# Layer 0's groups 4 to 7 as split half-precision products inside layer 1, state-space coefficients on GpSimd, last stores on three queues

### Which function is being tuned?

```
# x: (32, 32, 512)
x = x + einsum('bct,bcd->bdt', x, W0[cond])                       # layer 0: one of 16 32x32 matrices a sequence
x = x + x @ W1.T + b1 + 2 * (x @ A[slot]) @ B[slot]               # layer 1: 512x512, and a rank-16 pair a sequence
logits = x @ Wr.T + 5 * one_hot(lang)                             # layer 2: 512x512, 8 experts of rank 16
topw, topi = top_k(logits, 2); gates = scatter(softmax(topw))
x = x + x @ W2.T + 2 * sum_e gates_e * (x @ A2_e.T) @ B2_e.T
A = -exp(log_A_real) + 1j * A_imag;  dtA = A * exp(log_dt)        # layer 3: state-space convolution over time
Cs = C * (exp(dtA) - 1) / A                                       # 32 heads x 64 states
K = 2 * real(einsum('hn,hnl->hl', Cs, exp(dtA * arange(512))))
u = x * mask;  x = x + (causal_conv(u, K) + u * D) * mask
```

### What was edited?

Layer 0 keeps its float32 path for groups 0 to 3. For groups 4 to 7 ScalarE and VectorE split the input and the block-diagonal matrix into high and low float16 parts (`x0_high`, `x0_low`, and `w016`), and TensorE computes the transposed result at once in 12 products of 128 x 128 by 128 columns a group (`layer0_split`): there is no copy of the natural result and no transposition. Two of these groups stand behind each of layer 1's units (0, 0) and (1, 0). Unit (0, 0) takes its high products first, so that it can start ahead of the low parts. Unit (0, 1) is put ahead of the low-rank product of `la`. The state-space coefficients from the exponential series on move from VectorE to GpSimd, in 33 operations, nearly all of which wait for the one before. Tile 6's first two stores move from SyncE's queue to ScalarE's, and the very last store from ScalarE's to GpSimd's.

```diff
         for k in range(KC):
             add_unit(("w1t", k), 4 + k)
+        for g in range(NF):
+            add_unit(("x1n", g), g % 2)
         for g in range(NG0):
-            add_unit(("x1n", g), g % 2)
             add_unit(("l0", g), 2 + g % 4)
...
-            for t in range(NT - 1):
+            for t in range(NT - 2):
                 sp.wait_ge(out_ready, t + 1)
...
+            G = nc.gpsimd
+            pool.wait_ge(s4_reduced, 1)
+            r, q = lane_of(5), lane_of(6)
+            p2, rate = small_i[:, 1, 0:N].bitcast(F32), small[:, 2, 0:N]
+            em1, e1, inv = lane_of(7), lane_of(12), lane_of(15)
+            for n in range(EXP_TERMS - 1, 0, -1):
+                link(G.tensor_scalar(q, q, 1.0 / math.factorial(n), None, ALU.add))
+                link(G.tensor_tensor(q, q, r, ALU.mult))
+            link(G.tensor_tensor(em1, q, p2, ALU.mult))
+            link(G.tensor_tensor(e1, em1, p2, ALU.add))
+            link(G.tensor_scalar(p2, p2, -1.0, None, ALU.add))
+            link(G.tensor_tensor(em1, em1, p2, ALU.add))
+            pool.wait_ge(half_trig, 1)
+            ue, e_pair, pp, rr, ff, gg, hh = (pair(i) for i in (13, 16, 18, 20, 22, 24, 26))
+            swap = slice(None, None, -1)
+            link(G.tensor_tensor(ue, trig, both(trig[:, 0, :]), ALU.mult))
+            link(G.tensor_tensor(ue, ue, both(e1), ALU.mult))
+            link(G.tensor_scalar(ue, ue, 2.0, None, ALU.mult))
+            link(G.tensor_tensor(e_pair[:, 0, :], em1, ue[:, 0, :], ALU.subtract))
+            er, ei = e_pair[:, 0, :], ue[:, 1, :]
+            pool.wait_ge(ai_in, 16)
+            G.tensor_tensor(pp[:, 0, :], er, rate, ALU.mult)
+            link(G.tensor_tensor(pp[:, 1, :], ei, rate, ALU.mult))
+            G.tensor_tensor(rr[:, 0, :], ei, sAi[:, :], ALU.mult)
+            link(G.tensor_tensor(rr[:, 1, :], er, sAi[:, :], ALU.mult))
+            link(G.tensor_tensor(ff[:, 0, :], rr[:, 0, :], pp[:, 0, :], ALU.subtract))
+            link(G.tensor_tensor(ff[:, 1, :], rr[:, 1, :], pp[:, 1, :], ALU.add))
+            link(G.tensor_scalar(ff, ff, 2.0 * WS, None, ALU.mult))
+            link(G.tensor_tensor(ff, ff, both(inv), ALU.mult))
+            pool.wait_ge(c_in, 16)
+            c_pair = sC[:, :, :].rearrange("h n c -> h c n")
+            link(G.tensor_tensor(gg, c_pair, ff, ALU.mult))
+            link(G.tensor_tensor(hh, c_pair, ff[:, swap, :], ALU.mult))
+            z_flat = zcat.rearrange("h i c n -> h (i c) n")
+            link(G.tensor_tensor(z_flat[:, 4, :], gg[:, 0, :], gg[:, 1, :], ALU.add))
+            G.tensor_tensor(z_flat[:, 5:7, :], both(hh[:, 0, :]), both(hh[:, 1, :]), ALU.subtract).then_inc(z_ready, 1)
+            G.tensor_scalar(z_flat[:, 7, :], z_flat[:, 4, :], -1.0, None, ALU.mult).then_inc(z_ready, 1)
...
+            pool.wait_ge(out_ready, NT + 1)
+            pool.dma_start(out_head(NT - 1, HT - 1, T // 2, T),
...
-            for g in range(NG0):
-                if g + 1 < NG0:
+            for g in range(NF):
+                if g + 1 < NF:
                     x1_natural(g + 1)
                 x1_high(g)
+
+            def x0_high(g):
+                act.wait_ge(x_in[g], 16)
+                nc.scalar.activation(x16[:, 0, g - NF, :], x_sb[:, g, :], ACT.Copy).then_inc(x0_hi, 1)
+
+            x0_high(NF)
+            act.wait_ge(w0_ready, NG0)
+            nc.scalar.activation(w016[:, 0], w0_diag[:, NF:, :], ACT.Copy).then_inc(w016_hi, 1)
+            for g in range(NF + 1, NG0):
+                x0_high(g)
 
 
             def la_high(j):
...
                 act.wait_ge(lb_in[j], 16)
                 nc.scalar.activation(lb16[:, 0, j, :], lb_sb[:, j, :], ACT.Copy, scale=S1).then_inc(lb_hi, 1)
 
-            for j in range(NGA - 1):
+            x1_high(NF)
+            x1_high(NF + 1)
+            la_high(0)
+            la_high(1)
+            x1_high(NF + 2)
+            x1_high(NF + 3)
+            for j in range(2, NGA - 1):
                 la_high(j)
             for j in range(NGA):
                 lb_high(j)
...
+            act.wait_ge(out_ready, NT - 1)
+            for h in range(HT // 2):
+                act.dma_start(out_head(NT - 2, h, 0, T), out_sb[h * NB:(h + 1) * NB, NT - 2, :]).then_inc(out_put, 16)
             t = NT - 1
             act.wait_ge(out_ready, NT)
             for h in range(HT // 2, HT):
                 act.dma_start(out_head(t, h, 0, T // 2), out_sb[h * NB:(h + 1) * NB, t, 0:T // 2]).then_inc(out_put, 16)
             act.wait_ge(out_ready, NT + 1)
-            for h in range(HT // 2, HT):
+            for h in range(HT // 2, HT - 1):
                 act.dma_start(out_head(t, h, T // 2, T), out_sb[h * NB:(h + 1) * NB, t, T // 2:T]).then_inc(out_put, 16)
 
 
...
-            w0_blocks_of(3, 5)
-            w1t_low(1)
             dve.wait_ge(ai_in, 16)
             V.tensor_scalar(zcat[:, 0], rate.unsqueeze(1).to_broadcast([NH, 2, N]), dt, -1.0, ALU.mult, ALU.mult).then_inc(z_ready, 1)
             V.tensor_scalar(zcat[:, 1], sAi[:, :].unsqueeze(1).to_broadcast([NH, 2, N]), dt, None, ALU.mult).then_inc(z_ready, 1)
             dre, dim = zcat[:, 0, 0, :], zcat[:, 1, 0, :]
+            w0_blocks_of(3, 4)
+            w1t_low(1)
             x1_low(0)
             w1t_low(2)
             x1_low(1)
-            w0_blocks_of(5, 8)
             w1t_low(3)
             x1_low(2)
             x1_low(3)
-
+            w0_blocks_of(4, NG0)
+
+            def x0_low(g):
+                dve.wait_ge(x0_hi, g - NF + 1)
+                V.tensor_tensor(x16[:, 1, g - NF, :], x_sb[:, g, :], x16[:, 0, g - NF, :], ALU.subtract).then_inc(x0_ready, 1)
+
+            x0_low(NF)
+            dve.wait_ge(w016_hi, 1)
+            V.tensor_tensor(w016[:, 1], w0_diag[:, NF:, :], w016[:, 0], ALU.subtract).then_inc(w016_ready, 1)
+            x0_low(NF + 1)
             await_unit(dve, ("z", 0))
             V.tensor_scalar(bias_sb[:, :], ps(("z", 0))[:, 2 * NH:2 * NH + KC], S1, None, ALU.mult).then_inc(bias_ready, 1)
             z0 = ps(("z", 0))[:, 0:2 * NH].rearrange("p (a h) -> p a h", a=2)
             V.tensor_copy(zh[0:N], z0[0:N, :, 0:HH])
             V.tensor_copy(zh[N:P], z0[N:P, :, HH:NH]).then_inc(free_of(("z", 0)), 1)
-            x1_low(4)
-            x1_low(5)
-            x1_low(6)
-            x1_low(7)
+            x0_low(NF + 2)
+            x0_low(NF + 3)
+            x1_low(NF)
+            x1_low(NF + 1)
             dve.wait_ge(z_ready, 2)
             ha, hc = half_arg[:, 0, :], half_arg[:, 1, :]
             link(V.tensor_scalar(ha, dim, 0.5, None, ALU.mult))
...
                                              bias_sb[:, m:m + 1], dst[:, 0], ALU.add, ALU.subtract)
                 ins.then_inc(free_of(("l1", (m, n))), 1)
 
-            for j in range(NGA - 1):
+            la_low(0)
+            la_low(1)
+            x1_low(NF + 2)
+            x1_low(NF + 3)
+            for j in range(2, NGA - 1):
                 la_low(j)
             for j in range(NGA):
                 lb_low(j)
...
                 J = slice(2 * i, 2 * i + 2)
                 V.tensor_tensor(lora_h16[:, 1, J, :], lora_h[:, J, :], lora_h16[:, 0, J, :], ALU.subtract).then_inc(lh_ready, 1)
 
-            def both(v):
-                return v.unsqueeze(1).to_broadcast([NH, 2, N])
-
-            exp_reduce(dre, N, 5, 0)
             lora_masked(0)
             lora_masked(1)
-            q = exp_series(N, 5)
+            lora_low(0)
+            exp_reduce(dre, N, 5, 0)
+            lora_low(1)
             p2 = exp_power(N, 0)
-            em1, e1 = lane_of(7), lane_of(12)
-            ar, ai = lane_of(13), lane_of(14)
-            link(V.tensor_tensor(em1, q, p2, ALU.mult))
-            link(V.scalar_tensor_tensor(em1, p2, -1.0, em1, ALU.add, ALU.add))
-            link(V.scalar_tensor_tensor(e1, q, 1.0, p2, ALU.add, ALU.mult))
+            ar, ai, inv = lane_of(13), lane_of(14), lane_of(15)
             link(V.tensor_tensor(ar, rate, rate, ALU.mult))
             link(V.tensor_tensor(ai, sAi[:, :], sAi[:, :], ALU.mult))
-            lora_low(0)
-            lora_low(1)
             link(V.tensor_tensor(ar, ar, ai, ALU.add))
-            inv = lane_of(15)
-            link(V.reciprocal(inv, ar))
-            dve.wait_ge(half_trig, 1)
-
-            def both(v):
-                return v.unsqueeze(1).to_broadcast([NH, 2, N])
-
-            ue, e_pair, pp, rr, ff, gg, hh = (pair(i) for i in (13, 16, 18, 20, 22, 24, 26))
-            swap = slice(None, None, -1)
-            link(V.tensor_tensor(ue, trig, both(trig[:, 0, :]), ALU.mult))
-            link(V.scalar_tensor_tensor(ue, ue, 2.0, both(e1), ALU.mult, ALU.mult))
-            link(V.tensor_tensor(e_pair[:, 0, :], em1, ue[:, 0, :], ALU.subtract))
-            er, ei = e_pair[:, 0, :], ue[:, 1, :]
+            V.reciprocal(inv, ar).then_inc(s4_reduced, 1)
             x2_low(0)
             x2_low(1)
             x2_low(2)
...
             layer0(0)
-            for g in range(NG0):
```

(77 more changed lines are left out.)

### What does the profiler show before the change?

How to read it: one execution, slowest core, us unless ns; L and a number is a source line. 1 busy time by engine, 2 the same in 40 slices (tenths; PEclk the granted TensorE clock), 3 DMA queues, 4 the chain that set the end, 5 groups by cost and what they waited for, 6 DMA issues and landing times.

```text
span 113.4 us, 2919 instructions
## 1 busy us (share of the span) xinstructions
PE 104.0 (92%) x1131; PEld 61.5 (54%) x1131; DVE 76.6 (68%) x224; ACT 51.8 (46%) x92; POOL 24.9 (22%) x47
## 2 busy tenths in 40 slices
PE   5996996999999999999999999899999999999920
PEld 2326463664446747655669754345565556666810
DVE  4138889948969987898994998910162516776860
ACT  0043676479973194997897000352131213333200
POOL 5277786581000000000000000000003030333330
PEclk9999999999999999999999999999999999999999
DMA  0956898842259700000000000016999999999453
GB/s 10 313 169 138 281 297 223 256 122 48 63 196 313 74 2 0 9 0 0 0 0 6 0 3 6 0 23 188 336 357 349 361 356 355 357 363 362 124 132 85
DMA packets 23285, 17.79 MB, mean 157 GB/s; under 512 B 11532, under 2 KB 20160, under 8 KB 23272
## 3 DMA queue, kind: packets, MB, share of 16 engines
q1 hardware_dynamic: 21136, 14.28, 42.2%
q0 software_dynamic: 1056, 2.12, 6.1%
q10 hardware_dynamic: 1080, 1.22, 3.3%
HBM read 15.42 MB, written 2.18 MB: 155 GB/s over the span
## 4 chain that ended last, share of the span: by engine, by line
PE 59%; DVE 18%; issue 6%; ACT 5%; DMA 5%; POOL 4%; DVEq 0%
PE bank L1062 33%; PE bank L1220 11%; PE bank L1017 8%; POOL w_blocks L460 4%; DMA w_blocks<-in_L_cond_weights_dram,w_index 3%; PE bank L1037 3%; PE bank L1125 2%; PE bank L1083 2%; DVE w_diag L732 2%; DVE w_diag L962 1%; DVE arena L994 1%; DMA cond_bc<-in_itok_B_dram 1%; DVE conv_out L991 1%; DVE top_i L947 1%; ACT toep L577 1%
## 5 line engine op out<-in xcount | busy, mean ns | idle before, releaser
L484 POOL DMA_DIRECT2D out_dram<-arena x14 | 7.0, 501 | 76.4 <-DVE arena L994 76.4
L1062 PE MATMUL bank<-w2t,x2t 128*128 128x512 f16 x96 | 22.0, 379 | 0.0
L1062 PE MATMUL bank<-xt,w1t 128*128 128x512 f16 x96 | 21.4, 380 | 0.0
L1062 PEld LDWEIGHTS bank<-xt,w1t 128*128 128x128 f16 x96 | 9.2, 98 | 10.6
L1062 PEld LDWEIGHTS bank<-w2t,x2t 128*128 128x128 f16 x96 | 9.1, 98 | 10.6 <-ACT x_sb L628 0.3
L984 DVE TENSOR_TENSOR xt<-bank,xt 128x512 f16<-128x512 f32 x8 | 5.5, 691 | 13.3 <-ACT xt L633 13.3
L1220 PE MATMUL bank<-toep,xt 128*32 128x256 f16 (+3 forms) x408 | 14.4, 292 | 0.0
L1220 PEld LDWEIGHTS bank<-toep,xt 128*32 128x32 f16 x408 | 9.6, 97 | 4.7 <-issue 1.2
L633 ACT ACTIVATE xt<-bank 128x512 f16<-128x512 f32 x8 | 4.8, 595 | 11.4 <-PE bank L1017 11.4
L1037 PE MATMUL bank<-x_sb,w_diag 128*128 128x512 f32 x16 | 8.5, 624 | 1.1 <-DVE w_diag L732 1.0
L460 POOL DMA_INDIRECT w_blocks<-in_L_cond_weights_dram,w_index x8 | 7.8, 981 | 4.3 <-DVE w_index L715 2.2
(11 more groups left out here) (158 smaller groups left out, 153.3 us busy)
## 6 DMA issues: line engine op xcount, KB each, us to landing
toep<-conv_kernels SPq DMA_DIRECT2D x8, 1024.0 KB, 12.6
x_sb<-in_x_dram SPq DMA_DIRECT2D x8, 256.0 KB, 4.2
arena<-in_L_cond_W_dram ACTq DMA_DIRECT2D x1, 1024.0 KB, 6.3
arena<-in_L_cond_lora_As_dram SPq DMA_DIRECT2D x32, 32.0 KB, 2.3
arena<-in_L_cond_W_dram SPq DMA_DIRECT2D x1, 1024.0 KB, 5.2
out_dram<-arena POOLq DMA_DIRECT2D x14, 64.0 KB, 4.8
out_dram<-arena SPq DMA_DIRECT2D x14, 64.0 KB, 4.1
x_sb<-in_L_cond_A_dram SPq DMA_DIRECT2D x1, 256.0 KB
```

The lines of the kernel that those rows point to most:

```text
L484: pool.dma_start(out_head(t, h, 0, T), out_sb[h * NB:(h + 1) * NB, t, :]).then_inc(out_put_pool[t][h - HT // 2], 16)
L1062: last = mm(dst, lhs(a), rhs(b), start=first and i == 0, stop=final and i == n - 1)
```

### How fast was the old version?

| | |
|---|---|
| time, median of 3 runs | 115.22 us |
| time of the profiled execution, and its span | 115.38 us, 113.4 us |
| granted TensorE clock, mean | 0.999 |
| busy: TensorE, VectorE, ScalarE, GpSimd | 104.0, 76.6, 51.8, 24.9 us |
| chain that ended last, by engine | PE 59%, DVE 18%, issue 6%, ACT 5%, DMA 5%, POOL 4% |
| TensorE busy in 26 to 66 us | 40.0 of 40 us |
| TensorE idle ahead of the gated product of layer 2 (starts 73.83 us) | 0.49 us, released by VectorE |
| last addition on VectorE | starts 109.29 us, takes 0.43 us |

### Faster or slower?

Change in run time: +1.3%.

The changed kernel takes 117.3 us, the median of 6 executions (115.65 to 118.11), against 115.07 us of the kernel before beside it; the ratio is 1.0129, 95% interval 1.0093 to 1.0165. The ratio leaves out executions more than 1.5% above the fastest of their kernel (here 117.48 and 118.11 us), so it is not the quotient of the two medians. The execution shown here took 117.48 us, its span is 115.6 us and its mean granted clock 0.984.

What follows compares the result with a forecast made beforehand. The prediction took TensorE's order from 25 us on, plus the stores behind the last tile, to bound the kernel. 115.2 - 1.8 (TensorE) - 0.8 (stores) = 112.6 us, expected between 111.5 and 114.3.

Steps and rivals of the forecast that it cites:

- 1.8 us gained on TensorE: TensorE's order: 2.3 us gained by the split groups, less a 0.8 us wait for the coefficients, partly absorbed.
- 0.8 at the stores: End of kernel: without tile 6's pair SyncE's last pair starts near 109.9 us instead of 110.94; 0.8 us gained.
- a stall of 1.2 ahead of the first pair: TensorE, unit (0, 0)'s two split groups: they wait for VectorE's low parts until 22.6 us, a stall of 1.2 us.
- 2.3 us of lead: TensorE, layer 1's first units and the split groups: they end near 33.3 us instead of 35.6, 2.3 us gained.
- GpSimd's price per operation: Coefficients on GpSimd: 0.2 to 0.4 us for 64 or 128 values, so 33 operations take about 11 us.
- a wait of 0.8: TensorE at the coefficients: it wants them at 53.2 us, GpSimd has them at 54; a wait of 0.8 us.
- The chain's start: GpSimd's coefficients start when VectorE's reciprocal ends, put at about 43 us in the new order.
- its worst case: GpSimd at 0.5 us an operation: coefficients at 59.5 us, TensorE waits 6.3 us, the kernel takes about 116.5 us.
- partly absorbed: Behind the coefficients' wait: VectorE loses 5 us of short operations and the gating ends earlier, leaving 1.8 us gained.
- the strongest way to it: Way to a slower kernel: GpSimd at 0.5 us an operation, a 6.3 us wait, about 116.5 us; slower given 0.07.
- the main sum: Whole kernel: 115.2 less 1.8 on TensorE and 0.8 at the stores gives 112.6 us.

### Why was the prediction wrong?

**The main cause.** The forecast was 112.6 us, 1.8 us gained on TensorE and 0.8 at the stores; the kernel took 117.3. The change brings TensorE to the state-space coefficients 2.3 us earlier, at 53.2 us, and at the same time puts them on GpSimd, where they are ready only at 56.45. TensorE stands for 3.31 us, and behind that runs at half the clock, so that 12 products take 4.44 us instead of 2.76. That is 3.3 + 1.7 = 5.0 us lost against 2.3 gained; 0.65 us comes back ahead of layer 2's gated product, and the stores gain nothing. The terms as the traces show them add up to the median of 117.3 us: 115.2 - 2.3 + 3.3 + 1.7 - 0.65 = 117.25. With 12 of GpSimd's 33 operations (the exponential series) left out the wait is gone, and the changed kernel takes 112.81 us instead of 117.3.

**What was right: layer 0.** The forecast gave a split group (one of the four groups of layer 0 that now run as half-precision products) 0.73 us, a stall of 1.2 ahead of the first pair, and 2.3 us of lead. Two groups took 1.34 us (the 24 products start at 22.04, the next unit at 23.38), the stall was 0.52, and the lead was 2.3 us at the coefficients. That the lead comes out to the tenth is in part luck: the stall was 0.7 us shorter than forecast, and a wait of 0.48 us for VectorE, which forms the low parts of layer 1's result, was not in the forecast.

**The step that failed: GpSimd's price per operation.** The forecast took the time of one product of 768 values a lane, 1.48 us, scaled it down to 64 and 128 values, and put 33 operations at 11 us, ready at 54 us, for a wait of 0.8. Measured are 13.9 us, ready at 56.45 us, and a wait of 3.3: 0.28 to 0.31 us for a product of 64 values, 0.36 to 0.40 for an operation with a constant, 0.40 to 0.54 for 128 values, and 0.07 to 0.08 between two that wait for each other. From 64 to 128 values a product grows by 0.11 us, so by my estimate some 0.2 of its 0.31 do not depend on the width; scaling from a wide operation leaves just that out. The chain's start was forecast well (43, measured 42.5). Nor is the chain slowed by VectorE: the rows take the same 0.31 and 0.36 us while VectorE stands idle (42.41 to 43.65 us) and while it works, and in the kernel before with the coefficients alone moved the chain takes 13.97 us. On VectorE dependent products of 64 values had followed each other every 0.25 us (starts 51.34, 51.58, 51.83 in the kernel before); on GpSimd they do so every 0.36 to 0.40. The Trainium skill says in its page "GPSIMD Engine Reference", section "Key points", that VectorE is about twice as fast in elementwise work; the trace agrees only roughly, with some 1.5 times. The move cost more than that ratio: VectorE did each pair of constant and product of the series as one operation, six in 1.44 us from 39.35 us in the kernel before, and GpSimd's twelve take 5.1, from 42.51 to the next start at 47.59. The forecast had counted them all, so its miss is the price and not the count.

**The step that was missing: what a wait costs behind itself.** The forecast, and its worst case too, counted a wait of TensorE at no more than its own length. With 15 extra products put into the wait of the changed kernel, which moved GpSimd's end by no more than 0.14 us, the 12 products behind took 2.75 us, the clock there stayed at 1.00, and the kernel took 115.9 us instead of 117.3. So about 1.4 us of the loss in time (1.7 in the trace) is the clock. The cost is not paid in every execution: the one of the changed kernel with a mean granted clock of 0.996 took 115.65 us, the five with 0.971 to 0.984 took 116.94 to 118.11, and two of the ten with the extra products took 117.09 and 117.63 at 0.976 and 0.970. That fits, but a mean clock does not say where it fell: an execution of the kernel before with the stores alone changed has 0.984 too, and took 115.54 us.

**Absorption and VectorE's relief.** The forecast let the wait be partly absorbed since VectorE loses 5 us of short operations. Of 2.7 us behind, 0.65 do come back, all of it in the step ahead of the gated product (1.30 us from 74.62 us, against 1.95 from 71.88 in the kernel before), where TensorE had waited for VectorE in any case. The relief itself is worth nothing measurable: with the coefficients alone moved off VectorE its busy time falls from 76.6 to 71.8 us, but the kernel takes 115.32 us, ratio 0.9985 (0.9952 to 1.0017), and VectorE still starts the work on the exponentials at 61.95 us, 61.87 before: ScalarE makes these, and ends at 61.77 us in the kernel before.

**The stores: 0.8 us forecast, none there.** This step failed too. The forecast saw that SyncE's queue set the end, and assumed that its last pair would start near 109.9 us and that the other two queues end about there as well. With the stores alone changed the kernel takes 115.56 us against 115.43, ratio 1.0016 (0.9983 to 1.0049). SyncE's last pair started at 110.30 and took 1.8 to 2.0 us to land instead of 1.6; ScalarE's queue now issues five stores without a break and starts its last at 111.06 us, and that lands at about 113.0 us, as late as SyncE's last did. The two stores taken from one queue were put ahead of the last stores of another.

**The chance.** A slower kernel was given 0.07, and GpSimd at 0.5 us an operation was named as the strongest way to it. The 116.5 us given for that way do not follow from the forecast's own terms: a wait of 6.3 us instead of 0.8 makes 112.6 + 5.5 = 118.1, unless 1.6 us more were absorbed than in the main sum, which is not said. At the measured 0.42 the wait of 3.3 us alone outweighs the lead by 1.0 us, and the clock adds 1.7; a term whose price came from one row of another width deserved more.

### What carries over to other kernels?

A chain of dependent short operations that goes to a slower engine has to be priced by short operations there, and held against the time at which the other engines will want it after the change, not before: the same chain of 14 us cost nothing in the old order (115.32 us against 115.43) and some 5 us in the new one. A wait of TensorE of some 3 us was paid a second time in the clock in most executions here, so a move that gains on TensorE is worth checking for the one result that now comes too late. A store moved between queues gains only if the receiving queue still ends earlier.

### What did the runs show of the hardware?

The granted clock took two levels only, 1.00 and 0.50 (2.4 and 1.2 GHz). In the changed kernel it fell behind the wait of 3.31 us, when TensorE was already at work again, and rose near 60.9 us with TensorE at work throughout. It did not fall behind waits of 0.62 (coefficients alone moved) or 0.48 us. The Trainium skill, page "TensorE: Matmul & The Clock Gate", section "Part 1: The HAM clock gate (the "warmup" mystery)", names these two levels and says that activity releases the throttle; the trace agrees with both.

The kernel before with the stores alone changed has a fall of its own, near the start, behind a wait of 2.94 us:

```profile
9.65 2.86 PE L1025 MATMUL bank<-ident,arena 128*128 128x128 f32 x16 [2.94 <-DVE arena L710]
```

The clock is 0.50 there from about 10.9 to 14.3 us, and TensorE is 1.3 us later than in the kernel before at 15.02 us (13.74 there). Yet it is level again by 19.57 us (19.52 there), where the kernel before waits 1.03 us for the diagonal blocks and this one does not, and the execution took 115.54 us. So this stretch at half clock cost nothing: a wait further on took it up.

On GpSimd an operation with a constant and one source was slower than a product of two sources: 0.36 to 0.31 us at 64 values, 0.52 to 0.54 against 0.42 at 128. The steps from one start to the next say the same, 0.44 to 0.40 and 0.61 to 0.50 us. The Trainium skill, "GPSIMD Engine Reference", section "Engine selection", holds that one-source operations run at about line rate and two-source ones slower; the measured rows say the opposite at these widths, and they decide.

GpSimd's two products of 768 values, untouched by the change, took 1.90 and 1.92 us in the changed kernel and 1.48 and 1.47 before. They are as slow in both other kernels with the split groups (GpSimd's chain shortened, TensorE kept busy), and as fast as before in both without them (the stores alone, the coefficients alone). With the split groups VectorE works beside them with two sources from the same memory; without them one source of its operations there is the accumulator. The rows of the changed kernel, VectorE's timeline first:

```profile
22.94 0.69 DVE L853 TENSOR_TENSOR toep<-x_sb,toep 128x512 f16<-128x512 f32 x1
23.55 1.96 DVE L853 TENSOR_TENSOR toep<-x_sb,toep 128x512 f16<-128x512 f32 x1
```

```profile
23.06 1.90 POOL L487 TENSOR_TENSOR toep<-zh,powers 128x768 f32<-128x768 f32 x1 [2.23 <-DVE zh L863]
24.93 1.92 POOL L489 TENSOR_TENSOR toep<-zh,powers 128x768 f32<-128x768 f32 x1
```

VectorE's first operation of that kind takes its usual 0.69 us (0.69 and 0.68 at 20.58 and 21.85 too), and its second 1.96. The four ends, 23.6, 25.0, 25.5 and 26.9 us, alternate between the engines and lie 1.3 to 1.4 us apart for a product of GpSimd and some 0.55 for VectorE's second, as if the operations ran one after another. That the two hold each other up in this way is what the rows suggest; no run took one of them away. The Trainium skill, "GPSIMD Engine Reference", section "Key points", names contention with VectorE operations that have two sources in that memory, and the rows fit it.
